# Unread matmuls in TensorE's waits after the depth stage, and new orders of image loads, image stores and the last pairs' inverse

**Profiler page.** One profiled execution on the slowest core, in us unless ns is written; L12 is line 12 of the kernel. 1 busy time (PEld: TensorE's weight loads), 2 busy tenths in 40 slices (PEclk: granted clock), 3 DMA queues, 4 the chain that ended last, 5 costly groups with the idle time before them and its releaser, 6 DMA issues. The chain is left out here.

```text
span 936.8 us, 19050 instructions; the slowest of 8 cores (923.7 to 936.8 us)
## 1 busy us (share of the span) xinstructions
PE 682.3 (73%) x7562; PEld 472.9 (50%) x7562; DVE 588.8 (63%) x1610; ACT 346.4 (37%) x641; POOL 178.6 (19%) x161
## 2 busy tenths in 40 slices
PE   2999999991874566566566566537389999989766
PEld 2999999881542233233333333225134534456666
DVE  4799999852784546666654567426298786842413
ACT  3688888560311110111111111001276757562211
POOL 2455555441010000000000000003332213210000
PEclk9999999896886877777777778767599999999879
DMA  8689999986999999999999999832535424452424
GB/s 263 213 283 267 316 310 313 320 271 176 330 318 308 340 331 337 329 350 336 329 347 345 328 326 349 285 110 84 169 96 141 135 70 139 134 163 67 117 80 194
DMA packets 65671, 227.68 MB, mean 243 GB/s; under 512 B 18624, under 2 KB 45248, under 8 KB 51664
## 3 DMA queue, kind: packets, MB, share of 16 engines
q1 hardware_dynamic: 57784, 216.90, 72.2%
q0 software_dynamic: 2464, 6.23, 2.3%
q10 hardware_dynamic: 5336, 3.34, 1.4%
HBM read 191.40 MB, written 17.83 MB: 223 GB/s over the span
## 5 line engine op out<-in xcount | busy, mean ns | idle before, releaser
L680 PE MATMUL B_pm<-L_w,B_sz 128*32 128x256 f32 x1984 | 175.5, 517 | 138.5 <-DMA L_w<-in_L_conv_w 129.6
L680 PEld LDWEIGHTS B_pm<-L_w,B_sz 128*32 128x32 f32 x1984 | 79.2, 142 | 217.8 <-issue 107.9
L631 DVE TENSOR_TENSOR B_cross<-B_pm,L_diag 128x1024 f32<-128x1024 f32 x64 | 78.4, 1224 | 141.0 <-PE B_pm L680 139.7
L488 PE MATMUL A_ph<-A_fh,L_once 128*128 128x68 f32 x1024 | 130.1, 283 | 0.0
L488 PEld LDWEIGHTS A_ph<-A_fh,L_once 128*128 128x128 f32 x1024 | 128.0, 200 | 2.8
L595 ACT ACTIVATE B_sz<-B_pd 32x256 f32<-32x256 f32 x128 | 47.9, 374 | 206.8 <-PE B_pd L661 204.0
L636 DVE TENSOR_REDUCE B_r<-B_cross 128x128 f32<-128x1024 f32 x64 | 78.1, 1220 | 2.2
L587 POOL COPY B_t<-L_modes 128x1024 f32<-128x1024 f32 x15 | 15.6, 1040 | 317.5 <-PE B_pd L661 317.5
L499 PE MATMUL A_pz<-A_rows,A_fw 128*128 128x272 f32 x256 | 69.3, 416 | 0.5 <-ACT A_rows L355 0.5
L1266 ACT ACTIVATE C_square<-C_wk,K_shut 128x2048 f32<-128x2048 f32 x32 | 63.0, 1993 | 6.8 <-DVE C_wk L1414 6.8
L1642 PE MATMUL C_pu<-C_square,K_cb 128*32 128x512 f32 x384 | 54.3, 634 | 13.5 <-DVE C_ub L1427 9.3
(11 more groups left out here) (179 smaller groups left out, 1024.6 us busy)
## 6 DMA issues: line engine op xcount, KB each, us to landing
L_w<-in_L_conv_w SPq DMA_DIRECT2D x57, 2048.0 KB, 28.0
L_once<-in_x SPq DMA_DIRECT2D x14, 1024.0 KB, 10.4
L_w<-in_x SPq DMA_DIRECT2D x12, 1024.0 KB, 12.8
L_w<-in_L_conv_w SPq DMA_DIRECT2D x20, 512.0 KB, 8.2
spectra<-A_z SPq DMA_DIRECT2D x126, 64.0 KB, 7.0
A_x<-in_x SPq DMA_DIRECT2D x6, 1024.0 KB, 13.2
L_modes<-spectra SPq DMA_DIRECT2D x12, 512.0 KB
C_copies<-C_xt SPq DMA_DIRECT2D x40, 128.0 KB, 4.2
```

What stands on the lines that cost most here:

```text
L488: ins = pe.matmul(P_h[b][:, (g - lo) * width:(g - lo + 1) * width], XN[n % 2][:, g * 128:g * 128 + 128], fh[:, :], start=True, stop=True)
L631: dve.tensor_tensor(cross[:], P_m[half][:, :].rearrange("p (n b) -> p n b", b=8), l0.diag[:].unsqueeze(1).broadcast_to([128, 128, 8]), ALU ...
L680: ins = pe.matmul(P_m[half][kg * 32:kg * 32 + 32, at:at + 256], SZ[kw % 2][:, 2 * half + k2, hh * 4 + kg, 2 * s:2 * s + 2] .rearrange("p r ...
```

**Old kernel.**

| what | us |
|---|---|
| time, median of 3 | 936.9 |
| profiled execution, its own time | 938.7 |
| its span (slowest core, core 5) | 936.8 |
| spans of the 8 cores | 923.7 to 936.8 |
| TensorE busy | 682.3 (73%) |
| VectorE busy | 588.8 (63%) |
| ScalarE busy | 346.4 (37%) |
| granted clock of the 8 cores, mean | 0.850 to 0.861 |

**Task.**

```python
x = x + spectral_conv_3d(gn(x), w1..w4)        # 16 modes each way in depth, height, width
x = x + einsum('...ck,ck->...c', cubic_spline_bases(gn(x), grid), W)     # 8 bases per channel
x = x + conv3x3(sign(gn(x)), sign(W).sum(0)) + b.sum(0)                  # gn has a group's mean and variance
x = x + irfft2(einsum('bxyc,xycd->bxyd', rfft2(gn(x))[:, :32, :32], W))  # 32 x 32 modes, per image
```

**Patch.** Eight things. (1) `keep_warm`: 49 matmuls of bf16 (128x128 weights, 192 columns) into a PSUM bank that nobody reads before it is overwritten, in seven places ahead of the spline. (2) `load(2)` stands before the copies of pair 0 in SyncE's queue, not behind them. (3) `back0(2)` stands before the first `add_up`, not behind it. (4) The last four stores of `images` and the first two loads of it are shared by SyncE's and ScalarE's queues. (5) `normalise` takes its statistics by halves of the row, each after its own two turned blocks. (6) In the third pair of the last inverse, half of the copies from PSUM go to VectorE. (7) The last two pairs' `over_h3` and `over_w3` alternate in another order. (8) The first pair's output is stored from ScalarE's queue, between two parts of `keep_mixed`, not from SyncE's after all loads. In `phase_depth`'s `sync` a loop variable is renamed.

```diff
+        def store_images(eng, g, groups):
+
+            eng.wait_ge(s_y, 8 * g + 8)
+            for kg in groups:
+                eng.dma_start(dst[g, kg], Y[g % 2][kg * 32:kg * 32 + 2 * OWN].rearrange("p h k w o -> p h k (w o)")
+                              ).then_inc(y_out[g % 2], 16)
+
...
+            store_images(sp, TILES // 8 - 1, range(2, 4))
...
-                    act.wait_ge(s_y, t + 1)
-                    for kg in range(4):
-                        act.dma_start(dst[g, kg], Y[p][kg * 32:kg * 32 + 2 * OWN].rearrange("p h k w o -> p h k (w o)")
-                                      ).then_inc(y_out[p], 16)
+                    store_images(act, t // 8, range(4) if t < TILES - 1 else range(2))
...
+        def load_images(eng, i, images):
+
+            for d2 in images:
+                eng.dma_start(IM[i % 2][d2 * 64:d2 * 64 + 64], images_dram[i * PAIR + d2].rearrange("r k f -> (r k) f")
+                              ).then_inc(im_in[i % 2], 16)
+
...
+        def rows3_part(i, b2, d2):
+
+            return AI3[i % 2][:, 8 * b2:8 * b2 + 8].rearrange("q g (h d) -> q (g h) d", d=PAIR)[:, :, d2]
+
+        def rows3_kept(eng, i, b2):
+
+            done = 4 * i + 2 * b2 + 2
+            if i > PART_PAIRS:
+                done -= 2
+            elif i == PART_PAIRS:
+                done = 4 * i + b2 + 1
+                eng.wait_ge(s_ai3_dve, b2 + 1)
+            eng.wait_ge(s_ai3, done)
+
+        def store_out(eng, i):
+
+            eng.wait_ge(s_y3, 4 * i + 4)
+            eng.dma_start(outv[i], Y3[i]).then_inc(y3_out, 16)
+
         @block.sync
         def _(sp):
...
-                for d2 in range(PAIR):
-                    sp.dma_start(IM[i % 2][d2 * 64:d2 * 64 + 64], images_dram[i * PAIR + d2].rearrange("r k f -> (r k) f")
-                                 ).then_inc(im_in[i % 2], 16)
+                load_images(sp, i, (0,) if i == 0 else (0, 1))
                 sp.dma_start(X[i % 2], xv[i]).then_inc(x_in[i % 2], 16)
...
             load(0)
             load(1)
+            load(2)
             sp.wait_ge(s_tn, 2)
             for b in range(4):
                 copies(sp, 0, 0, 6 if b == 0 else ON_SP, b * 512, 512, first_in[b])
-            load(2)
             replicate(1, 0)
...
-            for i in range(OP):
-                sp.wait_ge(s_y3, 4 * i + 4)
-                sp.dma_start(outv[i], Y3[i]).then_inc(y3_out, 16)
+            for i in range(1, OP):
+                store_out(sp, i)
             sp.wait_ge(y3_out, 16 * OP)
...
-                    for d2 in range(PAIR):
-                        act.activation(AI3[i % 2][:, 8 * b2:8 * b2 + 8].rearrange("q g (h d) -> q (g h) d", d=PAIR)
-                                       [:, :, d2], H3[b2][d2][:, :], ACT.Copy).then_inc(s_ai3, 1)
-
+                    for d2 in range(1 if i == PART_PAIRS else PAIR):
+                        act.activation(rows3_part(i, b2, d2), H3[b2][d2][:, :], ACT.Copy).then_inc(s_ai3, 1)
+
+            load_images(act, 0, (1,))
             rows_back(0)
             turned(0, (0, 1, 2, 3))
             rows_back(1)
...
-            keep_mixed(1, (0, 1, 2, 3))
+            keep_mixed(1, (0, 1))
+            store_out(act, 0)
+            keep_mixed(1, (2, 3))
             store_mixed(act, 1, (2, 3))
...
             def normalise(i):
 
-                for b in range(4):
-                    k, before, use = bank_of("turn", i, b)
-                    dve.wait_ge(free[k], before + 1)
                 xi = XT[i % 3].rearrange("q (w h d) -> q d w h", h=H, d=PAIR)
-                for d2 in range(PAIR):
-                    for half in range(2):
+                for half in range(2):
+                    for b in (2 * half, 2 * half + 1):
+                        k, before, use = bank_of("turn", i, b)
+                        dve.wait_ge(free[k], before + 1)
+                    for d2 in range(PAIR):
                         ins = dve.bn_stats(bn1[:, d2, half * 6:half * 6 + 6], xi[:, d2, half * 8:half * 8 + 8])
                 ins.then_inc(s_bn1, 1)
...
+                if i == PART_PAIRS:
+                    dve.wait_ge(s_py3, 4 * (i - 1))
+                    for b2 in range(2):
+                        dve.wait_ge(s_h3, 4 * i + 2 * b2 + 2)
+                        dve.tensor_copy(rows3_part(i, b2, 1), H3[b2][1][:, :]).then_inc(s_ai3_dve, 1)
...
+            def keep_warm(times):
+
+                for n in range(times):
+                    pe.matmul(PF[:, 0:192], WC[:, 0, 0:4].rearrange("q w c -> q (w c)"),
+                              WC[:, 1].rearrange("q w c -> q (w c)"), start=True, stop=True)
+
+            keep_warm(16)
             back0(0)
+            keep_warm(4)
             back0_w(0, (0, 1, 2, 3))
+            keep_warm(6)
             turn(0, (0, 1, 2, 3))
             back0(1)
+            keep_warm(4)
             mean1_tensor(0)
+            keep_warm(3)
             variance1_tensor(0)
             back0_w(1, (0, 1, 2, 3))
+            keep_warm(10)
             turn(1, (0, 1, 2, 3))
+            back0(2)
+            keep_warm(6)
             for i in range(OP):
                 for n in range(TILES):
                     add_up(i, n)
                     if n == 0 and not first(i):
                         mean2_tensor(i - 1)
-                    if n == 0 and not end(i):
+                    if n == 0 and not end(i) and not first(i):
                         back0(i + 2)
...
+            over_h3(PART_PAIRS, 0)
+            over_h3(PART_PAIRS, 1)
             for b2 in range(2):
-                over_h3(PART_PAIRS, b2)
-            for i in range(PART_PAIRS, OP):
-                for b2 in range(2):
-                    if i + 1 < OP:
-                        over_h3(i + 1, b2)
-                    for b in (2 * b2, 2 * b2 + 1):
-                        over_w3(i, b)
+                for b in (2 * b2, 2 * b2 + 1):
+                    over_w3(PART_PAIRS, b)
+                over_h3(OP - 1, b2)
+            for b in range(4):
+                over_w3(OP - 1, b)
```

More of the change, by code:

```diff
@@ L572, in _ @@
                 if before > l0.RING:
-                    for dst, src, sem in others[0:4]:
-                        sp.dma_start(dst, src).then_inc(sem, 16)
+                    for to, src, sem in others[0:4]:
+                        sp.dma_start(to, src).then_inc(sem, 16)
                     others = others[4:]
+            store_images(sp, TILES // 8 - 1, range(2, 4))
         @block.gpsimd
@@ L972, in phase_images @@
         gw3 = pl.sb("gw3", [128, 128])
-        s_h3, s_ai3 = pl.sem("h3"), pl.sem("ai3")
+        s_h3, s_ai3, s_ai3_dve = pl.sem("h3"), pl.sem("ai3"), pl.sem("ai3_dve")
         w3_in = [pl.sem(f"w3_in{e}") for e in range(2)]
@@ L1681, in over_h3 @@
                 if i >= 1:
-                    pe.wait_ge(s_ai3, 4 * (i - 1) + 2 * b2 + 2)
+                    rows3_kept(pe, i - 1, b2)
                 elif b2 == 0:
@@ L1699, in over_w3 @@
             def over_w3(i, b):
-                pe.wait_ge(s_ai3, 4 * i + 2 * (b // 2) + 2)
+                rows3_kept(pe, i, b // 2)
                 if i == 0:
```

**Estimate beforehand.** The prediction took the order of SyncE's queue at the third stage's start as the bound. Gains of 16 + 5 + 1 = 22 us from 936.9 us gave 915.0 us, range 908.0 to 922.5.

**Effect.** The edit saved 1.9% of the run time.

| | before | changed |
|---|---|---|
| time, median of the runs on the same chip | 937.98 us (10 runs) | 920.36 us (9 runs) |
| ratio, 95% interval | | 0.981 (0.9791 to 0.9828) |
| span of the profiled execution, slowest core (core 5 in both) | 936.8 us | 920.4 us |
| mean granted clock of the cores | 0.850 to 0.861 | 0.860 to 0.869 |

A forecast was written before the change was run, and what follows sets the result against it.

The forecast's parts named there:

- the main term: Third stage's start: with `load(2)` ahead of the copies, pair 1's mean comes 14 to 17 us after they begin; about 16 us gained.
- the term for the way to the copies: Ahead of pair 0's copies: split stores, split image loads, statistics by halves and `back0_w(0)` shorten the way by about 5 us.
- 16 + 5 + 1 us: Forecast gains: 16 from the mean of pair 1, 5 on the way to the copies, 1 at the end; sum 22 us.
- The split of the four stores: On the way to the copies: splitting the four stores (2.48 us) gives about 1.2 us.
- The split of the first image loads: On the way to the copies: the split image loads give 0.5 us.
- charged with nothing in the forecast: Unread matmuls ahead of the spline: they mostly fill waits, so no cost was counted for them.
- The statistics by halves: On the way to the copies: statistics by halves give 1.2 us.
- full clock in the column inverse: `back0_w(0)`, 6.51 us at half clock: perhaps 2 us gained, as the unread matmuls may lift the clock.
- The end, forecast at 1 us: Kernel's end: same TensorE work without a gap; storing the first output earlier relieves the 6.98 us load of `mixed`, about 1 us.
- The step that later stages keep the gain: After the spline: later stages follow it without slack, so they should keep the 22 us gained.
- The strongest way to a slower end: Pair 2's 1.25 MB collide with first copies, clamps starve, half-clock unread matmuls sit on TensorE's path: about 941 us; slower 0.03.

**Why the prediction was nearly right, and where it counted wrong.**

Forecast were 915.0 us, 22 us less than before; measured are 920.36 us for 937.98, 17.6 us less (ratio 0.981, 0.9791 to 0.9828). The direction and the mechanism of the main term held, the term for the way to the copies did not. Of the 16 + 5 + 1 us forecast, 17.2, 0.3 and 0.4 came (medians of the cores); the first term's surplus hides part of the second's shortfall in the total.

**The main cause of the shorter time is the order of SyncE's queue.** Before, pair 2's images were asked for behind the 36 copies of pair 0. Each copy costs the queue 0.63 us, 22.8 us together, and TensorE, which works in program order, stood before pair 2's row inverse and kept pair 1's mean from VectorE. With nothing changed but that load ahead of the copies and that row inverse ahead of the first `add_up`, the kernel takes 914.27 us for 931.43 on that chip, ratio 0.9817 (0.9791 to 0.9843). With everything else kept and only this order put back it takes 931.89 us, ratio 0.9998. The Trainium skill ("DMA: Bandwidth & Descriptors", section "Issuing engines are not separate DMA queues") says that a further issuing engine saves only the time of initiating a DMA, usually small beside the DMA. Here one of these copies of 64 KB took 0.63 us to issue and 2.1 us (median) from issue to landing, but 36 in a row made 22.8 us of issuing, and that was what counted.

**The main term, forecast at 16 us, was 17.2.** Pair 1's mean was placed 14 to 17 us after the copies' start; it came 14.2 us after it on the slowest core, 14.6 us by the median. From the first clamp to that mean the time fell from 24.84 to 7.60 us (median of the cores). With the order alone it is 8.85 us, so the order carries 16.0 of the 17.2 us. The other 1.2 us come with the unread matmuls: without them some cores run the first `add_up` at half clock (1.93 and 1.86 us for 1.03). With everything but the unread matmuls it happens in three cores of eight, and the median is 7.61 us there too, so 1.2 us is their worth beside the order alone and not in every kernel.

**The step that failed is the 5 us on the way to the copies.** From the last output of the depth stage to the first clamp 37.1 us became 36.8 (medians of the cores), so 0.3 us were gained, and 0.9 in a second execution of the changed kernel. On the slowest core it was about 1 (36.91 to 35.96). Term by term:
- The split of the four stores was forecast at 1.2 us and gave 1.0 (4.93 to 3.89).
- The split of the first image loads was forecast at 0.5 us. The row inverse came 1.1 us later instead (3.31 to 4.43 us after the stage's start; 3.94 in the second execution). With the unread matmuls and the loads in one queue it also came late, 4.04 us; with the loads split and no unread matmuls it came after 3.29. So the split is worth nothing here, and the 16 unread matmuls ahead of the row inverse, charged with nothing in the forecast, cost 0.7 to 1.1 us. On the slowest core they end at 624.11 us and the row inverse starts at 625.28, released by the load; why that comes later is not shown.
- The statistics by halves were forecast at 1.2 us and full clock in the column inverse at 2. Together they gave 1.1 (16.54 to 15.48), and 1.3 without the unread matmuls, so full clock gave the median core nothing. On the slowest core the clock stayed at 0.50 until 633 us, two thirds through pair 0's column inverse: 6.51 us became 6.06. Full clock came for pair 1's, which the copies don't wait for. Where it did come in time it was worth the 2 us: in one core of the changed kernel's first profile pair 0's column inverse took 3.73 us at a granted clock of 0.99, and its statistics were done 2.1 us sooner after the row inverse than the median. Over the five profiles with unread matmuls that happened in 9 of 40 cores (3.69 to 3.87 us), and in none of the 24 without (5.16 to 6.69). So the size was about right, but full clock rarely came in time.
- 0.85 us went back at once (5.28 to 6.13 from the statistics to the copies). The statistics are ready at 640.9 us, but the row inverse of pair 1 holds TensorE until 641.5, and four unread matmuls stand before the mean. The forecast took VectorE's gain as the path's and didn't ask where TensorE stood. Without the unread matmuls 0.6 us goes back (5.87), and the whole way is 35.6 us. So by these medians the unread matmuls, charged with nothing in the forecast, take back 1.2 of the 1.5 us that the other parts gain.

**The end, forecast at 1 us, gave about nothing.** From the mean to the end 254.2 us became 253.8. That TensorE has the same work in the new order and nothing is won by it held: with the old order and copies in the last inverse the ratio is 0.9817, the same within the interval. With the first output's early store the load of `mixed` is 0.9 us shorter, and the stretch behind it 0.9 longer. That the store is the reason is not shown: with only the new load order and the unread matmuls the load was short too, 5.2 us for 6.6.

**The step that later stages keep the gain, since they follow the spline without slack, missed one thing, the clock.** A stretch of 48.2 us between two later groups of copies (709.02 to 758.76 us on the slowest core) became 49.8 in five cores of eight; on the slowest core it is the clock. In the windows of that stretch, core 5 before and then core 5 changed:

```profile
728.80:776.97 48.17, 44.35 (x455) 22.83 (x448) 39.52 (x86) 31.87 (x26) 11.29 (x14) 0.96 0.38 100
```

```profile
709.02:758.76 49.74, 45.92 (x453) 22.88 (x446) 39.57 (x86) 31.91 (x26) 11.32 (x14) 0.93 0.37 97
```

After the same wait of TensorE for VectorE, the chain of waits of the second has a turn of 1.79 us for 1.09 and the `add_up` matmuls behind it at 1.86 us for 1.00, both at half clock. The Trainium skill ("TensorE: Matmul & The Clock Gate", section "What's actually happening") says that the chip's look at TensorE runs freely, so that the same kernel changes its clock at different points. The cores agree: this stretch takes 48.2 or 49.8 us and nothing between, the longer one in five cores of the changed kernel's first profile and in two of its second. It is in none of the 16 cores of the two kernels with pair 2's load behind the copies, and in 19 of the 48 cores of the profiles with it ahead, with and without unread matmuls.

**The strongest way to a slower end**, pair 2's 1.25 MB colliding with the first copies, did not come: from the copies' start to the first clamp it is 7.00 us before and 6.98 after. The load was issued 8 us ahead of the copies. Nor did the clamps behind them starve: up to 720 us VectorE waits for copies only at the first clamp (slowest core), and from the copies' start to the mean the granted clock is 1.00, so the unread matmuls there don't run at half clock.

**What to carry to other kernels.**

List the transfers of one issuing queue in order and ask of each what stands behind it and when it could have gone out; a load that can go early should not stand behind dozens of small copies whose issue alone takes 22.8 us, and the compute that needs it should not stand ahead of work that is ready. A gain on one engine counts only up to the next engine's place in its own program: 1.1 us of earlier statistics lost 0.85 again behind a row inverse. Unread matmuls that keep the clock up pay only where real work follows at once on the path; here they were worth 1.2 us at one place by the medians, cost about 1 at another, and with the gap still open all the small parts together measured 0.9998.

**What the runs showed of the hardware.**

- Sixteen unread matmuls in TensorE's wait for a load go with a start of the first row inverse 0.7 to 1.1 us later, although they end before it: 3.3 us after the stage's start in the three profiles without them, 3.9 to 4.5 in the five with them (medians of the cores).
- Without any unread matmul, with only the row inverse of 64 matmuls ahead of them, the first `add_up`s already run at full clock in half of the cores: the mean comes after 7.6 us in three cores of eight (order alone) and in five (everything but the unread matmuls). With the unread matmuls it does in all eight of every profile with this order.
- With 20 unread matmuls around the first row inverse, the column inverse behind it runs at full clock in 9 cores of 40 (3.69 to 3.87 us, granted clock 0.99 to 1.00); without them in 0 of 24 (5.16 to 6.69 us, 0.55 to 0.71).
- Adding 49 unread matmuls to the order alone lengthened the far end of the kernel, from the last load of `mixed` on, from 27.5 to 30.0 us. All eight cores have a stop of TensorE of 1.89 to 2.29 us at the same place of that stretch, with a transfer of the instruction queue within the 1.0 us ahead of it (not shown to be its cause), and seven have slower column matmuls behind it. The whole change has as many unread matmuls and takes 27.2 us there, so the cause isn't their number; it stays open.
